# A tokenizer with four 128-row products a token in place of five, and weights scaled on three engines

## The diff under test

Pixels and weights are regrouped so that a token has four 128-pixel tiles: the inner block, which the image and one shifted copy use at the same place and which takes the sum of two scaled weights, and outer-column, outer-row and corner blocks. A row's tiles are one load of 3.4 MB into two buffers. For the inner tile VectorE makes one scaled weight per token and adds the other; ScalarE and GpSimd share the other three tiles. GpSimd does its share ahead of the reciprocal deviation of the group before. The bias product reads 128 rows, of which 116 are zero. Row loops on the engines are written out. The second buffer of squares in the image sums now lies in the second buffer of tiles, whose load waits for the sums.

```diff
-        self.xa = ctx.enter_context(nc.sbuf_tensor("x_aligned", [128, 2, GRID * IMAGES], F32))
-        self.xo = ctx.enter_context(nc.sbuf_tensor("x_offset", [128, 4, (GRID + 1) * IMAGES], F32))
-        self.gbr = ctx.enter_context(nc.sbuf_tensor("parts_row", [PARTS, 2, GRID * D], BF16))
-        self.s_xa = [nc.alloc_semaphore(f"x_aligned_loaded{i}") for i in range(2)]
-        self.s_xo = [nc.alloc_semaphore(f"x_offset_loaded{i}") for i in range(4)]
+        self.x = ctx.enter_context(nc.sbuf_tensor("x_row_tiles", [128, 2, GRID * TILES_IN * IMAGES], F32))
+        self.gbr = ctx.enter_context(nc.sbuf_tensor("parts_row", [128, 2, GRID * D], BF16))
+        self.s_x = [nc.alloc_semaphore(f"x_tiles_loaded{i}") for i in range(2)]
         self.s_gb = [nc.alloc_semaphore(f"parts_row_loaded{i}") for i in range(2)]
-        self.xa_d = a["x_al"].rearrange("p r c b -> p (r c b)")
-        self.xo_d = a["x_off"].rearrange("p r c b -> p (r c b)")
+        self.x_d = a["x_tiles"].rearrange("p r c k b -> p (r c k b)")
         self.gb_d = kept.gb
+    def load_x(self, eng, row, n):
+        w = GRID * TILES_IN * IMAGES
+        eng.dma_start(self.x[:, n % 2, :], self.x_d[:, bass.ds(row * w, w)]).then_inc(self.s_x[n % 2], 16)
 
     def load_parts(self, eng, row, n):
...
-        sq = sb("squares", [128, 2, 3 * ROW])
+        sq = [sb("squares", [128, 3 * ROW]), rows_in.x[:, 1, 0:3 * ROW]]
...
-                for n in range(4):
-                    rows_in.load_xo(sp_, n, n)
-                    if n < 2:
-                        rows_in.load_xa(sp_, n, n)
+                rows_in.load_x(sp_, 0, 0)
                 sp_.wait_ge(s_gbw, 16 * 12)
+                sp_.wait_ge(s_zero, 2)
                 for n in range(2):
                     rows_in.load_parts(sp_, n, n)
+                sp_.wait_ge(s_sums, 1)
+                rows_in.load_x(sp_, 1, 1)
...
+                nc.gpsimd.memset(tok["stT"][:, :], 0.0).then_inc(s_zero, 1)
+                nc.gpsimd.memset(rows_in.gbr[:, :, :], 0.0).then_inc(s_zero, 1)
...
-        wg = sb("scaled_weights", [128, 4, VARIANTS, D])
+        x, gbr, s_x, s_gb = rows_in.x, rows_in.gbr, rows_in.s_x, rows_in.s_gb
+        wg = sb("scaled_weights", [128, 4, TILES_IN, D])
+        wc = sb("centre_weights", [128, 4, D])
...
-            with eng.Fori(0, 2) as i:
+            for i in range((GRID - 1) // ROW_UNROLL):
                 for j in range(1, ROW_UNROLL + 1):
                     row(i, j)
-            for j in range(1, ROW_UNROLL + 1):
-                row(2, j)
...
+        def on_pool(pj):
+            return (1, 3) if pj % 2 == 0 else (3,)
+
+        def on_act(pj):
+            return (2,) if pj % 2 == 0 else (1, 2)
...
-                            for v in (3, 4):
-                                last = nc.scalar.activation(wg[:, slot(pj), v, :], tok["w"][:, v, :], ACT.Copy,
-                                                            scale=tok["gamma"][:, bass.ds(t, 1), v])
+                            for k in on_act(pj):
+                                last = nc.scalar.activation(wg[:, slot(pj), k, :], tok["w"][:, k + 1, :], ACT.Copy,
+                                                            scale=tok["gamma"][:, bass.ds(t, 1), k + 1])
...
-                        for pj in range(GROUP_AT[g], GROUP_AT[g] + GROUP_N[g]):
+                        t = GRID * (ROW_UNROLL * i + j) + GROUP_AT[g]
+                        if t > 0:
+                            dve.wait_ge(s_wgd, t)
+                        for n in range(GROUP_N[g]):
+                            last = nc.vector.tensor_scalar(wc[:, n, :], tok["w"][:, 0, :],
+                                                           tok["gamma"][:, bass.ds(t + n, 1), 0], None, ALU.mult)
+                        last.then_inc(s_wc, 1)
+                        own_wait(dve, s_wc, GROUPS * (ROW_UNROLL * i + j) + g + 1, s_mh)
+                        for n in range(GROUP_N[g]):
+                            pj = GROUP_AT[g] + n
                             weights_free(dve, i, j, pj)
-                            t = GRID * (ROW_UNROLL * i + j) + pj
-                            for v in range(3):
-                                last = nc.vector.tensor_scalar(wg[:, slot(pj), v, :], tok["w"][:, v, :],
-                                                               tok["gamma"][:, bass.ds(t, 1), v], None, ALU.mult)
-                            last.then_inc(s_wgd, 1)
+                            nc.vector.scalar_tensor_tensor(out=wg[:, slot(pj), 0, :], in0=tok["w"][:, 1, :],
+                                                           scalar=tok["gamma"][:, bass.ds(t + n, 1), 1],
+                                                           in1=wc[:, n, :], op0=ALU.mult, op1=ALU.add)\
+                                .then_inc(s_wgd, 1)
...
+                def rstd(i, j, g):
+                    q = GROUPS * (ROW_UNROLL * i + j) + g
+                    pj, n = GROUP_AT[g], GROUP_N[g]
+                    pool.wait_ge(s_mv, q + 1)
+                    if GROUPS * j + g > 0:
+                        pool.wait_ge(s_rs, q)
+                    nc.gpsimd.tensor_tensor(ve[:, 0:n], mv[:, j % 2, pj:pj + n, 1], eps[:, 0:n], ALU.add)\
+                        .then_inc(s_ve, 1)
+                    pool.wait_ge(s_ve, q + 1)
+                    nc.gpsimd.tensor_tensor(rs[:, j % 2, pj:pj + n], ve[:, 0:n], mhalf[:, 0:n], ALU.pow)\
+                        .then_inc(s_rs, 1)
+
                 def row(i, j):
                     for g in range(GROUPS):
-                        q = GROUPS * (ROW_UNROLL * i + j) + g
-                        pj, n = GROUP_AT[g], GROUP_N[g]
-                        pool.wait_ge(s_mv, q + 1)
-                        if GROUPS * j + g > 0:
-                            pool.wait_ge(s_rs, q)
-                        nc.gpsimd.tensor_tensor(ve[:, 0:n], mv[:, j % 2, pj:pj + n, 1], eps[:, 0:n], ALU.add)\
-                            .then_inc(s_ve, 1)
-                        pool.wait_ge(s_ve, q + 1)
-                        nc.gpsimd.tensor_tensor(rs[:, j % 2, pj:pj + n], ve[:, 0:n], mhalf[:, 0:n], ALU.pow)\
-                            .then_inc(s_rs, 1)
+                        for pj in range(GROUP_AT[g], GROUP_AT[g] + GROUP_N[g]):
+                            weights_free(pool, i, j, pj)
+                            t = GRID * (ROW_UNROLL * i + j) + pj
+                            for k in on_pool(pj):
+                                last = nc.gpsimd.tensor_scalar(wg[:, slot(pj), k, :], tok["w"][:, k + 1, :],
+                                                               tok["gamma"][:, bass.ds(t, 1), k + 1], None, ALU.mult)
+                            last.then_inc(s_wgp, 1)
+                        if (at := lagged(i, j, g, 1)) is not None:
+                            rstd(*at)
...
+                            for ready in (s_wgd, s_wga, s_wgp):
+                                pe.wait_ge(ready, GRID * pi + pj + 1)
+                            for k in range(TILES_IN):
+                                at = (TILES_IN * pj + k) * IMAGES
+                                last = nc.tensor.matmul(o, x[:, j % 2, at:at + IMAGES], wg[:, slot(pj), k, :], start=False,
+                                                        stop=k == TILES_IN - 1 and n == GROUP_N[g] - 1)
                             last.then_inc(s_tok, 1)
```

More of the change, by code:

```diff
@@ L32 @@
 VARIANTS = 5
+TILES_IN = 4
 PIXELS = 10 * 104 * 104
@@ L148, in __init__ @@
     def __init__(self, nc, ctx, kept, a):
-        self.xa = ctx.enter_context(nc.sbuf_tensor("x_aligned", [128, 2, GRID * IMAGES], F32))
-        self.xo = ctx.enter_context(nc.sbuf_tensor("x_offset", [128, 4, (GRID + 1) * IMAGES], F32))
-        self.gbr = ctx.enter_context(nc.sbuf_tensor("parts_row", [PARTS, 2, GRID * D], BF16))
-        self.s_xa = [nc.alloc_semaphore(f"x_aligned_loaded{i}") for i in range(2)]
-        self.s_xo = [nc.alloc_semaphore(f"x_offset_loaded{i}") for i in range(4)]
+        self.x = ctx.enter_context(nc.sbuf_tensor("x_row_tiles", [128, 2, GRID * TILES_IN * IMAGES], F32))
+        self.gbr = ctx.enter_context(nc.sbuf_tensor("parts_row", [128, 2, GRID * D], BF16))
+        self.s_x = [nc.alloc_semaphore(f"x_tiles_loaded{i}") for i in range(2)]
         self.s_gb = [nc.alloc_semaphore(f"parts_row_loaded{i}") for i in range(2)]
-        self.xa_d = a["x_al"].rearrange("p r c b -> p (r c b)")
-        self.xo_d = a["x_off"].rearrange("p r c b -> p (r c b)")
+        self.x_d = a["x_tiles"].rearrange("p r c k b -> p (r c k b)")
         self.gb_d = kept.gb
-    def load_xa(self, eng, row, n):
-        w = GRID * IMAGES
-        eng.dma_start(self.xa[:, n % 2, :], self.xa_d[:, bass.ds(row * w, w)]).then_inc(self.s_xa[n % 2], 16)
+    def load_x(self, eng, row, n):
+        w = GRID * TILES_IN * IMAGES
+        eng.dma_start(self.x[:, n % 2, :], self.x_d[:, bass.ds(row * w, w)]).then_inc(self.s_x[n % 2], 16)
     def load_parts(self, eng, row, n):
         w = GRID * D
[L166 to L170, removed]
```

(70 more changed lines are left out.)

## What the kernel has to compute

```python
concat = jnp.concatenate((x, lu, ru, ld, rd), axis=1)  # x and four copies shifted by 4 rows and 4 columns
normed = (concat - mean) * jax.lax.rsqrt(var + EPS)    # mean and variance of each image
normed = normed * gamma[None] + beta[None]
y = conv_general_dilated(normed, W, window_strides=(8, 8), padding='VALID') + b   # 10 channels, 8x8 patches
h = y                                                   # 128 images x 169 tokens x 128
h = h + attention(layernorm(h))
h = h + one_expert_ffn(layernorm(h))
```

## Baseline

| what | before |
|---|---|
| median time | 1020.36 us |
| profiled execution: time, span | 1020.77 us, 1018.8 us |
| busy share of the span: TensorE, VectorE, ScalarE, GpSimd | 89%, 73%, 60%, 50% |
| mean rate of DMA over the span | 100 GB/s |
| small add of the layernorm on GpSimd (L627), mean | 198 ns |

### Profiler output for the unedited kernel

The page is one execution under the profiler, slowest core; times in us unless marked ns, Lnnn a source line. Parts: engine busy times, 40 slices in busy tenths (PEclk is TensorE's granted clock), DMA queues, the critical chain, the costliest instruction groups (busy, mean ns, idle before and its releaser), DMA issues. The chain is left out here.

```text
span 1018.8 us, 28437 instructions
## 1 busy us (share of the span) xinstructions
PE 901.7 (89%) x8343; PEld 814.3 (80%) x8344; DVE 743.8 (73%) x2713; ACT 606.5 (60%) x1337; POOL 507.2 (50%) x533
## 2 busy tenths in 40 slices
PE   5658999999996999999999999820999999999994
PEld 5537998999995889888988999720799999999983
DVE  3996887878885677766776666632688888888882
ACT  3214777777774444444444444400799999999982
POOL 0001222222221127757776677764366666677874
PEclk8578999999997999999999999955999999999998
DMA  8720535344322133323222222113233332323320
GB/s 348 269 123 17 195 107 188 129 147 169 113 97 97 36 119 90 96 60 85 72 75 71 63 69 74 53 31 97 57 86 87 88 85 75 89 80 88 86 80 9
DMA packets 76390, 101.86 MB, mean 100 GB/s; under 512 B 15021, under 2 KB 63535, under 8 KB 75786
## 3 DMA queue, kind: packets, MB, share of 16 engines
q1 hardware_dynamic: 61642, 77.68, 23.9%
q0 software_dynamic: 14080, 22.55, 7.3%
q10 hardware_dynamic: 576, 0.54, 0.2%
HBM read 65.38 MB, written 36.29 MB: 100 GB/s over the span
## 5 line engine op out<-in xcount | busy, mean ns | idle before, releaser
L1410 POOL DMA_INDIRECT out<-ffn_out_rows,ffn_rows x184 | 201.7, 1096 | 107.8 <-DVE ffn_x_n L1471 64.9
L845 POOL DMA_INDIRECT rows_by_expert<-attn_payload,attn_row_index x192 | 197.0, 1026 | 61.5 <-issue 53.3
L673 PE MATMUL bank<-tok_scaled_weights,x_offset 128*128 128x128 f32 x1352 | 179.7, 276 | 0.0
L673 PEld LDWEIGHTS bank<-tok_scaled_weights,x_offset 128*128 128x128 f32 x1352 | 165.8, 193 | 0.0
L540 ACT ACTIVATE tok_scaled_weights<-w_tok_sb,gamma_sb 128x128 f32<-128x128 f32 x338 | 112.9, 391 | 73.7 <-PE bank L673 58.8
L1439 ACT ACTIVATE ffn_gelu<-bank,b_sb 128x256 f32<-128x256 f32 x368 | 144.0, 481 | 2.6 <-PE bank L1540 2.6
L1556 PE MATMUL bank<-w_hi,ffn_gelu_hi 128*128 x736 | 131.0, 219 | 0.0
L1558 PE MATMUL bank<-w_hi,ffn_gelu_lo 128*128 x736 | 130.3, 219 | 0.0
L1557 PE MATMUL bank<-w_lo,ffn_gelu_hi 128*128 x736 | 130.1, 218 | 0.1
L1488 DVE TENSOR_TENSOR ffn_gelu_lo<-ffn_gelu,ffn_gelu_hi 128x1024 f16<-128x1024 f32 x92 | 112.7, 1225 | 22.9 <-ACT ffn_gelu_hi L1450 20.6
L597 DVE TENSOR_SCALAR tok_scaled_weights<-w_tok_sb,gamma_sb 128x128 f32<-128x128 f32 x507 | 103.9, 279 | 28.7 <-PE bank L673 28.7
(11 more groups left out here) (194 smaller groups left out, 2155.2 us busy)
## 6 DMA issues: line engine op xcount, KB each, us to landing
x_offset<-x_off SPq DMA_DIRECT2D x14, 896.0 KB, 7.3
ffn_rows<-rows_by_expert SPq DMA_DIRECT2D x92, 132.0 KB, 2.2
x_aligned<-x_al SPq DMA_DIRECT2D x13, 832.0 KB, 4.7
h_rows<-tok_h_row SPq DMA_DIRECT2D x13, 832.0 KB, 6.7
hnT<-x_al SPq DMA_DIRECT2D x4, 2496.0 KB, 21.6
attn_h_in<-h_rows SPq DMA_DIRECT2D x64, 117.0 KB
attn_w_ffn_f<-w SPq DMA_DIRECT2D x8, 512.0 KB, 4.4
attn_h_in<-h_rows SPq DMA_DIRECT2D x128, 26.0 KB
```

Source lines behind the costliest of these rows:

```text
L673: last = nc.tensor.matmul(o, patch, wg[:, slot(pj), v, :], start=False, stop=v == VARIANTS - 1 and n == GROUP_N[g] - 1)
L845: nc.gpsimd.indirect_dma_start(out=kept.by_expert[:, :], out_offset=bass.IndirectOffsetOnAxis(ap=idx[0:n, b % 4, 3 * j + k:3 * j + k + 1], ...
L1410: nc.gpsimd.indirect_dma_start(out=out[:, :], out_offset=bass.IndirectOffsetOnAxis(ap=pay[:, j % SLOT_UNROLL, k, D + 3:D + 4].bitcast(I32) ...
```

## Measured

Run time went up by 3.3%.

The changed kernel took 1054.45 us, median of four runs (1053.69 to 1056.49), beside 1020.81 us before; the ratio is 1.0331 (95% interval 1.0313 to 1.0349). It was forecast faster, at 1012 us.

What follows compares the result with a forecast made beforehand. TensorE was taken as the limit, saving 36 us alone, most of it lost to a loop through GpSimd's scaling. Rows of 16.8 to 17.6 us against 17.7, thirteen rows saving 8 us, gave 1012 us, between 992 and 1036.

Steps and rivals of the forecast that it cites:

- TensorE's saving: TensorE's work in the stage: one of five f32 products dropped, 1.36 to 1.14 us a token, 36 us less.
- the loop that eats it: From a group's end on TensorE through layernorm steps to GpSimd's next scaling: about 5.0 us, leaving 1 to 12 us saved.
- the price of a scaling on GpSimd: GpSimd's weight scaling: perhaps 0.3 us each, one or two in the loop, estimated from VectorE's 0.28 us.
- Contention: Rival: GpSimd's scaling contends with VectorE; loop 6 us, row 18.8 us, time about 1035 us; chance of slower 0.34.
- the length of the loop: Between groups: two groups take 5.0 + 3.4 us, 4.2 each, so 16.8 to 17.6 us a row against 17.7.
- The prediction's way to a slower kernel: Rival: GpSimd's scaling costs 0.6 us or more, or contends with VectorE; loop 6 us, about 1035 us; slower 0.34.

## Review

### Why the prediction was wrong

**The cause.** The change gave GpSimd 260 weight scalings of 0.63 us and put them, in its program order, behind the reciprocal deviations of the layernorm, so that TensorE's next weights waited for the statistics of a group it had just finished. TensorE stood idle 66.2 us for weights from GpSimd, and the kernel went from 1020.8 to 1054.45 us. With the scalings left out it took 1002.77 us; with the same scalings, the first token of each group merely put ahead of the reciprocal deviation, 1019.17 us. So GpSimd's work alone brings the kernel back to about its old time, and its place in the order makes it slower.

**Right: TensorE's saving, and the loop that eats it.** The prediction had TensorE alone save 36 us by dropping one of five products, 1.14 us a token in place of 1.36. In the run without GpSimd's scalings TensorE was busy 14.5 us in a row of 13 tokens, 1.12 us each. The prediction then had most of the saving lost to a loop through eviction, statistics, normalisation, aggregation, GpSimd's power and GpSimd's scaling. That loop is there: GpSimd waited 45.8 us on the mean and variance, and the reordering, which takes only the scalings of a group's first token out of the loop, brought this to 8.0 us and the time down by 35.3 us.

**Wrong, first: the price of a scaling on GpSimd.** The prediction set 0.3 us, from VectorE's 0.28, and added up the work of TensorE, VectorE and ScalarE but not that of GpSimd. Measured, the mean of a scaling's record was 0.631 us in the changed kernel. With twelve in a row and VectorE idle it was 0.611 us, one every 0.584 us. VectorE's duration was no measure of GpSimd's: in a row, the same scaling came every 0.203 us on the one and every 0.584 us on the other. Contention, named in the prediction as another reason for a high price, adds 0.04 to 0.07 us. At 20 scalings a row GpSimd's work in the tokenizer is 220.8 us (160.9 for the scalings, the rest for add and power), nearly the 230 us that the whole stage took before; so even without the loop there was almost nothing to win. The kernel with the other order shows just this: GpSimd busy 61.51 of 64 us, and 1019 us.

The Trainium skill, GPSIMD Engine Reference, section 4.1 (Engine selection), advises VectorE over GpSimd for elementwise work and calls one-input operations there "roughly line-rate". The trace agrees with the advice (0.584 against 0.203 us in a row). It does not agree with the second part, if that means VectorE's rate: each further element cost GpSimd 2.5 ns, beside 0.25 us fixed, while VectorE's whole operation came to 0.203 us / 128 = 1.6 ns an element. The Trainium skill, GPSIMD Engine Reference, section 8 (Key points), says that the two engines share their SBUF interfaces and contend when VectorE is in a two-port mode or has two SBUF inputs. The trace agrees for two inputs, with 0.649 against 0.584 us for GpSimd and 0.318 (8.27 / 26) against 0.270 (3.24 / 12) for VectorE. Beside VectorE's one-input form GpSimd took 0.626 us; whether that form ran in a two-port mode no run here shows.

**Wrong, second: the length of the loop.** The prediction's way to a slower kernel took 0.6 us a scaling and came to a loop of 6 us, two groups in 6 + 3.4 = 9.4 us, rows of 18.8 us and 1035 us. The price was that, but in the changed kernel the rows were 20.0 us at best. The loop was counted from the end of a group on TensorE, and two groups were taken to share it. In a row of 20.0 us this came out for the last two groups (9.3 us, from 217.48 to 226.80 us in the trace) and not for the first two (10.7 us, from 206.82 to 217.48). For the eviction of a group stands, on ScalarE, behind the scalings of the next group, and the fourth token of a four-token group can be scaled only when that group's first token has left TensorE, which itself waited for GpSimd. So in that part of the row the loop runs from one group's start to the next one's: 6.87 us, where the products of the four tokens took 3.81.

**Missing: the clock.** The prediction had no term for TensorE's clock, which was granted in full in the stretch that it counted from. In the changed kernel five of ten rows had a granted clock of 0.85 to 0.92 and took 21.0 to 22.2 us, some 7 us more in all than rows of 20.0 us. In one of these the granted clock was 0.52 (about the lower of two levels, 1.2 of 2.4 GHz) from 234 to 237 us, after TensorE had waited 2.56 us for GpSimd's weights. A row of 20.0 us had the same wait and a granted clock of 1.00 behind it. With the first token put ahead, the granted clock was 1.00 in all of eleven rows. No run takes the clock apart from the waits.

**Where 36 us went.** Taken by steps from the 985 us that TensorE alone would give (1020.9 - 36, the estimate of the prediction): the run without GpSimd's scalings took 1002.8, some 18 us more, with TensorE waiting 28.9 us for VectorE's two-input operation, which stands behind the same layernorm steps. Of these, 9.8 us followed on waits of ScalarE for the stores of finished rows, which landed after 10.5 us in place of 6.7. GpSimd's scalings in the better order bring it to 1019.2, 16 us more, with GpSimd full. The order of the change brings it to 1054.45, 35 us more, its share of the lower clock included. The steps are differences between runs, and the first rests on an estimate. How its 18 us divide between VectorE's order and the later stores was read from the waits and not tried.

**No cause of the loss: loads and loops.** The rows' loads are 3.4 MB and the loops are written out in the run of 1002.77 us as well, which is faster than the kernel before (1020.9 us), and in the changed kernel ScalarE waited 0.9 us in all for a store. That the larger loads cost nothing is not shown: by the later stores they may hold a part of the 18 us above.

**The dose.** Cutting GpSimd's scalings from 20 to 13 a row, 91 fewer in all, saved 22.9 us (1031.56 us), 0.25 us each, since GpSimd's wait for the mean and variance grew from 45.8 to 65.6 us. A price per operation times a count is worth its sum only where the engine never waits.

### What to carry to other kernels

When work moves to an idle engine, take its price on that engine from a trace of that engine, or measure it: here 0.63 us for what looked like 0.3. Then follow the engine's program order: work that feeds the bottleneck engine must not stand behind a step that waits for the bottleneck engine's own output. An engine that was busy 28% of the stretch (18.24 of 64 us) became the pace by its price and by its order, and moving the scalings of each group's first token ahead of the wait was worth 35 us, two thirds of what taking all of its new work away was worth.

### What the runs showed of the hardware that was not expected

- One-input f32 scaling on GpSimd, 128 partitions: 0.33, 0.584 and 0.90 us for 32, 128 and 256 elements, with VectorE idle.
- VectorE pays for the sharing too: its two-input operation went from 0.270 to 0.318 us apiece beside GpSimd's scalings, its one-input form only from 0.203 to 0.213 (7.65 / 36).
- The stores of finished rows, same size as before, landed after a median of 10.1 us beside the 3.4 MB loads of the changed kernel, where it was 6.7 us; without GpSimd's scalings it was 10.5 us, with the other order 11.7. In the changed kernel ScalarE waited 0.9 us for them, with the other order 12.9, and without GpSimd's scalings 13.8, of which 9.8 us reached TensorE. So a part of the next gain would run into it.
- After a wait of 2.56 us TensorE's granted clock was 0.52 over 3 us, in a row that took 21.3 us; after the same wait it was 1.00 in a row of 20.0 us.
